# Last expert block carries gates and biases, norm weights load earlier, short products use both row halves

### What does this kernel compute?

```python
# mixture 0: all experts written out, the gates pick two
h = jax.nn.relu(jnp.einsum('btc,ech->bteh', x, W1) + b1)
y = jnp.einsum('bteh,ehc->btec', h, W2) + b2
out = jnp.einsum('bte,btec->btc', gates, y)
# mixture 2 (norm weights, capacity, no biases)
x_ln = layer_norm(x, ln2_w)
dispatched = jnp.einsum('tec,td->ecd', sec, x_flat)
h = jax.nn.gelu(jnp.einsum('ecd,edh->ech', dispatched, c_fc), approximate=False)
out = jnp.einsum('tec,ecd->td', cb, jnp.einsum('ech,ehd->ecd', h, c_proj_e))
# mixture 4 (gated hidden layer, no biases)
g_r = jax.nn.silu(jnp.einsum('td,edf->etf', xf, Wg_r))
u_r = jnp.einsum('td,edf->etf', xf, Wu_r)
routed_out = jnp.einsum('etd,te->td', jnp.einsum('etf,efd->etd', g_r * u_r, Wd_r), combine)
```

### What does the change do?

- `disp` ends at slot 736 (`USED`), and the last group of each mixture but mixture 2 computes three blocks instead of four; one VectorE copy of `w1` and one of `w2` is dropped for it.
- In mixtures 0, 1 and 3 the gates are copied to the columns of `comb` behind slot 736, and the second-layer biases are loaded to the last 32 rows of `ylast`, which stands for `yplace` in the last `add`. The gate transposes, their ScalarE copy and the bias products are dropped.
- In mixtures 2 and 4 (`split_rows`) the last 64 channels stand twice on the partitions, 0 to 63 and 64 to 127: the tokens through doubled columns of `xn_hi`, `xn_lo` and an extra transpose, and the weights as two halves of 384 columns. `up` computes the second piece of both column halves with different rows, alternating. The row of `rw1` that a block copies is 1152 wide instead of 1536.
- The norm weights of attention 3 and mixture 2 are loaded while attention 0 ends instead of after the weights for mixture 2.

```diff
+USED = SLOTS - 32
...
-        disp = sb("disp", [P, TT, SLOTS], F32R)
-        xn_hi, xn_lo = sb("xn_hi", [P, TT, C + 1], F32R), sb("xn_lo", [P, TT, C + 1], F32R)
+        disp = sb("disp", [P, TT, USED], F32R)
+        xn_hi, xn_lo = sb("xn_hi", [P, TT, 2 * P], F32R), sb("xn_lo", [P, TT, 2 * P], F32R)
         hplace = sb("hplace", [P, 768])
         hT = sb("hT", [P, CHUNKS * P])
         yplace = sb("yplace", [P, C])
+        ylast = sb("ylast", [P, C])
...
+        def split_rows(m):
+            return not MOE[m]["b"]
+        def rows_of(m, c):
+            return P if c == 0 or split_rows(m) else CR + 1
+        def w1_width(m):
+            return 768 + 384 if split_rows(m) else 2 * 768
...
             def load_w1(m, p):
 
                 pair, w = slice(2 * p, 2 * p + 2), a[f"M{m}_w1"]
-                top, rest = rw1[:, pair, 0:768], rw1[0:CR, pair, 768:2 * 768]
-                if MOE[m]["cap"]:
+                if m == 2:
                     sp.dma_start(rw1[0:CH, pair, 0:768], w[pair, :, 0:768].rearrange("e p n -> p e n")).then_inc(w1_in[p], 16)
                     sp.dma_start(rw1[CH:P, pair, 0:768], w[pair, 0:P - CH, 768:2 * 768].rearrange("e p n -> p e n")).then_inc(w1_in[p], 16)
-                    sp.dma_start(rest, w[pair, P - CH:CH, 768:2 * 768].rearrange("e p n -> p e n")).then_inc(w1_in[p], 16)
+                    for b in range(2):
+                        at = 768 + b * 384
+                        sp.dma_start(rw1[b * CR:(b + 1) * CR, pair, 768:1152], w[pair, P - CH:CH, at:at + 384].rearrange("e p n -> p e n"))\
+                            .then_inc(w1_in[p], 16)
                 else:
-                    sp.dma_start(top, w[pair, :, 0:768].rearrange("e p n -> p e n")).then_inc(w1_in[p], 16)
-                    sp.dma_start(rest, w[pair, 0:CR, 768:2 * 768].rearrange("e p n -> p e n")).then_inc(w1_in[p], 16)
+                    sp.dma_start(rw1[:, pair, 0:768], w[pair, :, 0:768].rearrange("e p n -> p e n")).then_inc(w1_in[p], 16)
+                    if m == 4:
+                        for e in range(2 * p, 2 * p + 2):
+                            load_halves(rw1[:, e, 768:1152], w[e], w1_in[p])
+                    else:
+                        sp.dma_start(rw1[0:CR, pair, 768:2 * 768], w[pair, 0:CR, 768:2 * 768].rearrange("e p n -> p e n")).then_inc(w1_in[p], 16)
+            def load_halves(to, w, landed):
+                for b in range(2):
+                    half = w[0:CR, 768:2 * 768].rearrange("p (h u n) -> p u h n", h=HB, u=2)[:, b]
+                    sp.dma_start(to[b * CR:(b + 1) * CR].rearrange("p (h n) -> p h n", h=HB), half).then_inc(landed, 16)
...
+            def load_b2(m):
+                sp.dma_start(ylast[P - 32:P - 32 + MOE[m]["n"], :], a[f"M{m}_b2"]).then_inc(b2_in, 16)
...
+            sp.wait_ge(ylast_clear, 1)
+            load_b2(0)
...
+                    if n in (1, 2):
+                        sp.wait_ge(sum_psum, n)
+                        load_b2(2 * n - 1)
...
                     if n == 2:
                         for m in (3, 4):
                             load_small(m)
+                    if n == 3:
+                        sp.wait_ge(proj_psum, TT * 4)
+                        load_shared(3)
+                elif n < 2:
+                    sp.wait_ge(proj_psum, TT * (n + 1))
+                    load_attn(n + 1)
+                    load_small(n + 1)
+                    if n == 0:
                         sp.dma_start(lnw[:, :, :], a["lnw"]).then_inc(lnm_in, 16)
                         sp.wait_ge(thirds_ready, 1)
                         sp.dma_start(lnm[0:CH, 0:1], a["lnw"][:, 1, 0:1], allow_slow_non_contiguous=True).then_inc(lnm_in, 16)
                         sp.dma_start(lnm[CH:P, 0:1], a["lnw"][0:P - CH, 1, 1:2], allow_slow_non_contiguous=True).then_inc(lnm_in, 16)
                         sp.dma_start(lnm[0:CR, 1:2], a["lnw"][P - CH:CH, 1, 1:2], allow_slow_non_contiguous=True).then_inc(lnm_in, 16)
-                    if n == 3:
-                        sp.wait_ge(proj_psum, TT * 4)
-                        load_shared(3)
-                elif n < 2:
-                    sp.wait_ge(proj_psum, TT * (n + 1))
-                    load_attn(n + 1)
-                    load_small(n + 1)
+                        sp.dma_start(lnm[CR:P, 1:2], a["lnw"][P - CH:CH, 1, 1:2], allow_slow_non_contiguous=True).then_inc(lnm_in, 16)
...
-                pool.tensor_tensor(xn_lo[:, :, :], xn[:, :, :], xn_hi[:, :, :].bitcast(F32), ALU.subtract).then_inc(xn_lo_ready, 1)
+                ends = ((0, C + 1),)
+                if split_rows(m):
+                    ends = ((0, C), (C, 2 * P))
+                for first, end in ends:
+                    at = min(first, P)
+                    ins = pool.tensor_tensor(xn_lo[:, :, first:end], xn[:, :, at:at + end - first], xn_hi[:, :, first:end].bitcast(F32), ALU.subtract)
+                ins.then_inc(xn_lo_ready, 1)
...
+                pool.memset(comb[:, :, USED:SLOTS], 0.0).then_inc(tail_ready, 1)
+                if MOE[m]["b"]:
+                    n = MOE[m]["n"]
+                    pool.wait_ge(tail_ready, 2 * OPEN[m] + 1)
+                    pool.tensor_copy(comb[:, :, USED:USED + n], gates[:, :, 0:n]).then_inc(tail_ready, 1)
...
-                    pool.tensor_copy(sw1[:, 1], rw1[:, bass.ds(ids[d], 1), :].rearrange("p a n -> p (a n)")).then_inc(w1c_pool, 1)
+                    pool.tensor_copy(sw1[:, 1, 0:n1], rw1[:, bass.ds(ids[d], 1), 0:n1].rearrange("p a n -> p (a n)")).then_inc(w1c_pool, 1)
...
-                act.activation(xn_hi[:, :, :], xn[:, :, :], ACT.Copy).then_inc(xn_hi_ready, 1)
+                if split_rows(m):
+                    act.activation(xn_hi[:, :, 0:C], xn[:, :, 0:C], ACT.Copy)
+                    act.activation(xn_hi[:, :, C:], xn[:, :, P:C], ACT.Copy).then_inc(xn_hi_ready, 1)
+                else:
+                    act.activation(xn_hi[:, :, 0:C + 1], xn[:, :, :], ACT.Copy).then_inc(xn_hi_ready, 1)
...
-                        at, rows = (c * P, ROWS[c]) if moe_next else (c * CH, CH)
+                        at, rows = (c * P, (P, CR + 1)[c]) if moe_next else (c * CH, CH)
+                        if BLOCKS[k] == ("moe", 4) and c:
+                            pe.matmul(bank[B_LN[t]][CR:P, P:2 * P], xn[:, t, P:C], ident, start=True, stop=True)
+                            rows = CR
                         ins = pe.transpose(bank[B_LN[t]][0:rows, c * P:(c + 1) * P], xn[:, t, at:at + rows], ident)
...
+                def used(r, n):
+                    return n - 1 if r == ROUTED[m] - 1 and not cfg["cap"] else n
...
-                        pe.wait_ge(w1c_dve, 2 * (d + 1))
+                        pe.wait_ge(w1c_dve, 2 * (d + 1) - OPEN[m] - (r == ROUTED[m] - 1))
+                    def piece(b, c, i):
+                        rows = slice(b * CR, (b + 1) * CR) if c and split_rows(m) else slice(0, rows_of(m, c))
+                        if kind == "shared":
+                            weights, tokens = shw1, xT[rows, c, g * P:(g + 1) * P]
+                        else:
+                            weights = rw1[:, r * n + i] if kind == "static" else sw1[:, i]
+                            tokens = xdT[rows, c, r * P + i * w:r * P + (i + 1) * w]
+                        to = bank[B_HP[at % 2][b]][i * P // n:(i + 1) * P // n, 0:384]
+                        if c and split_rows(m):
+                            weights = weights[rows, 768:1152]
+                        elif glu:
+                            weights = weights[rows, 0:768].rearrange("p (h u n) -> p u h n", h=HB, u=2)[:, b]
+                            to = to.rearrange("p (h n) -> p h n", h=HB)
+                        else:
+                            weights = weights[rows, c * 768 + b * 384:c * 768 + (b + 1) * 384]
+                        return pe.matmul(to, tokens, weights, start=(c == 0), stop=(c == KC - 1))
                     for b in range(2):
-                        if cfg["b"] and r == 1 and b == 1:
-                            pe.wait_ge(gT_ready, BIAS[m] + 1)
-                        for c in range(KC):
-                            for i in range(n):
-                                rows = ROWS[c]
-                                if kind == "shared":
-                                    weights, tokens = shw1[0:rows, c * 768:(c + 1) * 768], xT[0:rows, c, g * P:(g + 1) * P]
-                                else:
-                                    tokens = xdT[0:rows, c, r * P + i * w:r * P + (i + 1) * w]
-                                    if kind == "static":
-                                        weights = rw1[0:rows, r * n + i, c * 768:(c + 1) * 768]
-                                    else:
-                                        weights = sw1[0:rows, i, c * 768:(c + 1) * 768]
-                                to = bank[B_HP[at % 2][b]][i * P // n:(i + 1) * P // n, 0:384]
-                                if glu:
```

(74 more changed lines are left out.)

61 lines of the change are left out of this document (28 added, 33 removed).

### What did one profiled run look like?

One profiled execution on the slowest core, in us unless ns is written; L12 is line 12 of the kernel. 1 busy time (PEld: TensorE's weight loads), 2 busy tenths in 40 slices (PEclk: granted clock), 3 DMA queues, 4 the chain that ended last, 5 costly groups with the idle time before them and its releaser, 6 DMA issues.

```text
span 437.7 us, 9641 instructions
## 1 busy us (share of the span) xinstructions
PE 402.1 (92%) x3763; PEld 271.7 (62%) x3763; DVE 260.7 (60%) x663; ACT 176.3 (40%) x427; POOL 121.8 (28%) x152
## 2 busy tenths in 40 slices
PE   8999999989899999979899878989899999798986
PEld 6777755556667656555668656656675656664543
DVE  3785686944674776844575396522354676557673
ACT  1495153621393344511691285132043344233251
POOL 6821273510011354410012001210027133117250
PEclk9999999999999999999999899999999999999999
DMA  6599920071696100452798000349932005950000
GB/s 175 134 228 284 340 65 1 11 212 41 179 364 234 58 1 1 98 122 76 191 234 326 1 0 2 109 109 309 336 114 83 2 1 158 283 211 1 1 1 19
DMA packets 22684, 56.00 MB, mean 128 GB/s; under 512 B 4232, under 2 KB 7255, under 8 KB 22640
## 3 DMA queue, kind: packets, MB, share of 16 engines
q1 hardware_dynamic: 22452, 55.29, 43.1%
q10 hardware_dynamic: 188, 0.10, 0.1%
HBM read 53.21 MB, written 2.18 MB: 127 GB/s over the span
## 4 chain that ended last, share of the span: by engine, by line
PE 69%; DVE 7%; issue 6%; SPq 6%; ACT 5%; DMA 4%; POOL 2%; DVEq 0%; ACTq 0%; POOLq 0%
PE bank L1175 20%; PE bank L1219 11%; PE bank L846 5%; PE bank L1186 4%; PE bank L1251 3%; PE bank L996 3%; PE bank L969 3%; ACT sw L688 3%; PE bank L1244 2%; PE bank L1012 2%; PE bank L1127 2%; DMA lnm<-in_lnw_dram 2%; PE bank L883 2%; PE bank L1215 2%; DMA sw<-rel_scratch 1%
## 5 line engine op out<-in xcount | busy, mean ns | idle before, releaser
L846 PE MATMUL bank<-warm 128*128 128x256 f32 x204 | 52.2, 397 | 1.2 <-DVE warm L1723 1.2
L585 POOL COPY sw<-rw 128x1536 f32 x16 | 34.5, 2155 | 58.5 <-PE bank L1175 48.4
L1629 DVE COPY sw<-rw 128x1536 f32 x32 | 40.4, 1272 | 15.5 <-PE bank L1175 12.8
L761 ACT ACTIVATE hT<-bank 128x384 f32<-128x384 f32 x34 | 16.4, 488 | 79.5 <-PE bank L1186 79.5
L688 ACT ACTIVATE sw<-bank,nmax 128x256 f32<-128x256 f32 (+1 forms) x96 | 43.5, 487 | 11.2 <-DVE nmax L1451 6.8
L1175 PE MATMUL bank<-sw,qT 65*32 65x384 f32 (+1 forms) x512 | 44.4, 486 | 2.0 <-DVE sw L1629 2.0
L846 PEld LDWEIGHTS bank<-warm 128*128 128x128 f32 x204 | 38.4, 198 | 5.5 <-DVE warm L1723 1.2
L543 POOL COPY sw<-rinv 128x64 f32<-128x64 f32 x48 | 9.6, 237 | 101.5 <-DVE rinv L1464 98.4
L1219 PE MATMUL bank<-sw,hT 128*32 128x192 f32 x672 | 32.5, 329 | 4.7 <-DVE sw L1637 4.7
L1175 PE MATMUL bank<-rw,qT 128*32 128x384 f32 (+3 forms) x320 | 33.0, 487 | 1.9 <-issue 1.0
L1175 PEld LDWEIGHTS bank<-sw,qT 65*32 65x32 f32 (+1 forms) x512 | 16.9, 110 | 22.0 <-issue 18.1
(11 more groups left out here) (189 smaller groups left out, 731.9 us busy)
## 6 DMA issues: line engine op xcount, KB each, us to landing
rw<-in_M_w_dram SPq DMA_DIRECT2D x16, 1152.0 KB, 17.6
rw<-in_M_w_dram SPq DMA_DIRECT2D x16, 768.0 KB, 8.1
rw<-in_M_w_dram SPq DMA_DIRECT2D x20, 384.0 KB, 9.8
rw<-in_M_w_dram SPq DMA_DIRECT2D x8, 576.0 KB, 11.8
wqkv<-in_A_wqkv_dram SPq DMA_DIRECT2D x4, 432.0 KB, 4.2
rel_scratch<-sw SPq DMA_DIRECT2D x4, 372.0 KB, 2.6
wproj<-in_A_wproj_dram SPq DMA_DIRECT2D x4, 288.0 KB, 5.1
sw<-rel_scratch SPq DMA_DIRECT2D x10, 96.0 KB
```

Of the source, the lines that this page charges most:

```text
L585: pool.tensor_copy(sw1[:, 1], rw1[:, bass.ds(ids[d], 1), :].rearrange("p a n -> p (a n)")).then_inc(w1c_pool, 1)
L846: pe.matmul(bank[b][:, 0:T], warm[:, 0:P], warm[:, :], start=True, stop=True)
L1629: dve.tensor_copy(sw1[:, 2 + i], rw1[:, bass.ds(ids[4 * i + d], 1), :].rearrange("p a n -> p (a n)")).then_inc(w1c_dve, 1)
```

### How long did it take before?

| | |
|---|---|
| time, median of 3 runs | 436.86 us (436.8 to 448.3) |
| the profiled execution | 439.47 us |
| span of its trace | 437.7 us |
| TensorE matmul busy | 402.1 us (92%) |
| VectorE busy | 260.7 us (60%) |
| ScalarE busy | 176.3 us (40%) |
| GpSimd busy | 121.8 us (28%) |
| DMA | 56.00 MB, mean 128 GB/s |
| chain of waits, TensorE's share | 69% |
| chain of waits, VectorE's share | 7% |
| mean granted TensorE clock | 0.996 |

### Faster or slower?

Change in run time: -3.1%.

| | before | with the change |
|---|---|---|
| time, median | 437.71 us (4 runs, 436.8 to 448.3) | 423.44 us (4 runs, 423.12 to 424.93) |
| profiled execution, and its span | 439.47 us, 437.7 us | 423.75 us, 421.9 us |
| TensorE matmul busy | 402.1 us | 391.9 us |
| VectorE busy | 260.7 us | 250.1 us |
| mean granted TensorE clock | 0.996 | 0.998 |

The ratio, of the means, is 0.9687, with a 95% interval of 0.9647 to 0.9728: 13.7 us less. It leaves out one execution of the kernel before, of 448.3 us, which was over 1.5% above the fastest and counts as a slower state. Beside a second set of 11 runs of the kernel before (436.53 us) the change took 423.12 us, ratio 0.9679 (0.9654 to 0.9704), 13.4 us less. The two traces differ by more, 15.8 us of span, since the profiled execution of the kernel before was itself 2.6 us above the median of its first three runs.

What follows compares the result with a forecast made beforehand. TensorE was taken to set the end in the five mixtures. Terms 7.0 + 1.2 + 1.7 + 1.5 + 1.7 - 0.3 = 12.8 us less gave 424 us, range 419 to 429.

Steps and rivals of the forecast that it cites:

- Row halves: Third and fifth mixtures: overlapping 64-row products save 0.58 us in each of 12 groups, 7.0; narrower VectorE copies in fifth, 1.2.
- New work: The new PoolE, transpose and split-copy work costs about 0.3 us.
- Three blocks in the last group: Last dynamic group needs one VectorE second-layer copy instead of two: half of 2.29 us in fourth mixture, 0.6 in fifth; 1.7.
- Biases in the last block: Bias products of 0.84 us in each of three mixtures go; VectorE's copies stand close behind, so 0.5 each, 1.5 us.
- Norm weights early: ScalarE resumes at 241.84 us though its transposes were done at 240.11; the early load gives 1.7 us.
- The rival, late first-layer weights in the fifth mixture: Fifth mixture: weights in 20 transfers arrive about 12 us late while halves don't overlap: 440 us; slower given 0.03.

### Why was the prediction right?

The kernel went from 436.5 to 423.1 us in paired runs, 13.4 us; the forecast was 12.8 us less, 424 us. The main cause is that the 64-row products of two column halves now run on different row halves of TensorE at the same time: with both halves put on the same rows the kernel took 430.64 us, 7.5 us more. That the total came so close is luck in part: the largest term was too large and two others too small.

- **Row halves, forecast 7.0 us for products and 1.2 for narrower copies.** Right in kind, too large. A group of first-layer products fell from 2.58 to 2.10 us, 0.48 and not 0.58, so 5.8 us over 12 groups. Ideally two of the group's four equal phases coincide, which would save 0.64; the rest, some 0.15 us, is the price for going from 128-row to 64-row tiles: with both halves on the same rows a group took 2.73 us against 2.58, 0.15 more. In the fifth, gated mixture the VectorE copy of 1.38 us left the chain, and the dynamic groups came every 4.9 to 5.1 us instead of 6.2. That stage got 4.9 us shorter, of which some 1.1 is left for the copies. Without the row halves, all else kept, the kernel took 429.06 us, so they are worth 5.9 us with the new work they need.
- **New work, forecast 0.3 us.** It cost three times that. The step into the fifth mixture grew by 0.9 us: with one more product for each of two tiles between the transposes, TensorE took 1.46 us from the first of them to the next warm product instead of 0.57. Making them all plain products changed nothing (423.49 us).
- **Three blocks in the last group, forecast 1.7 us.** Undersized: alone it took the kernel before from 436.39 to 432.68 us, and the stages of its trace show 3.1 us. The forecast counted it only where the chain of waits named VectorE. In the first two mixtures the chain went by GpSimd's copy, though that was over 1.5 us before TensorE started; VectorE's copy of the hidden layer stood behind its two weight copies there too.
- **Biases in the last block, forecast 1.5 us.** 2.3 us by the stages of two traces: 0.3 and 0.6 in the first two mixtures, where a VectorE copy stands behind the removed work, and 1.4 in the fourth, where the chain shows no such copy and the saving of TensorE shows whole. With that copy moved ahead, another 1.0 us came off (422.15 us).
- **Norm weights early, forecast 1.7 us.** In the trace of the kernel before they cost 2.0 us of waiting and 1.7 us of lower clock behind it, which the forecast had not counted. In timed runs the early load alone gave 2.3 us by the means (0.8 to 3.7) and 1.1 by the medians, and taken out of the changed kernel it cost 0.5 us, within noise. In four traces with the late load these small transfers landed 1.7, 1.3 and 0.4 us behind the transposes and just in time, so the early load removes a risk more than a fixed cost. Why exactly they land when they do is open: nothing was run on the queue.
- **The rival, late first-layer weights in the fifth mixture.** It did not happen: its static groups started right behind the shared expert's second layer (1.21 us of products ended at 386.10 us, the group began at 386.11), 20 transfers or not.

The clock is open in part. After an idle stretch of 2.06 us the granted clock fell to 0.63 over 4.6 us; in another kernel 1.60 us of waiting for the same late weights left it at 1.00 and the products at full speed. So neither late operands nor DMA traffic (0 GB/s in the slow stretch) explain it. That the longer idle time does rests on one execution: the run meant to show it, with more warm products, had no gap to fill.

### What carries over to other kernels?

Where a contraction has a short second piece, put it on the other row half for half of the output columns: 64-row products then overlap two by two, in any order. Here their results went to different banks, and no run put them into one. Gather the products of one tile shape, for the change of shape cost 0.15 us a group. Where a chain of waits ends in one of several copies, look for what each engine does behind its own copy before calling the others harmless, and move copies of the last round into buffers that are already free (2.5 us here). Copies given to VectorE and GpSimd at the same time don't simply halve the time: check in the trace whether one waits for the other.

### What did the runs show of the hardware?

- Eight products on eight tiles of 64 rows by 32 columns ran together: a group took 2.10 us against 2.73 with both halves on the same 64 rows, 0.63 us less, when two of four equal phases are 0.64. The change of shape cost 0.15 us beside that. Alternating or one half after the other made no difference (423.12 and 423.19 us).
- A VectorE copy of weights that started while GpSimd copied weights as good as waited for it. VectorE's copy of 128x1536 took 0.95 us with nothing of GpSimd's beside it. Started into GpSimd's, it ended 0.81 or 0.82 us behind GpSimd's copy in all 106 cases of fourteen traces, and took up to 1.76 us beside one of 2.26. At 128x1152 it took 0.74 to 0.76 us alone and 1.62 us when started 0.15 us into GpSimd's.
- Three blocks side by side took the same 2.58 us as four.
- Two 64-column products into different halves of the columns started 0.01 us apart; a 64-column transpose behind a 64-column product started 0.36 us later.
- An idle stretch of 2.06 us of TensorE before attention 3 was followed by a granted clock of 0.63 for 4.6 us, one of 1.60 us in another kernel by 1.00.
